# Edge stage of a graph block: ring groups released by the next product's first matmul, source indices copied by ScalarE

## The chip, the cores and the metric

The kernel runs on one core of one Trainium2 chip. The metric is the device time of one execution in microseconds (us); three runs of the kernel before were timed. All other times come from one execution taken by the hardware profiler. PE is TensorE's matmul, PEld its weight load, DVE is VectorE, ACT is ScalarE, POOL is GpSimd, SP is SyncE.

## The reference

A layer over 6,250 nodes of width 512 with 100,000 directed edges, sorted by destination. Cut to what matters here:

```
xn = layernorm(x)
# graph part: both sides scaled by 1/sqrt(degree)
msgs = (xn @ W)[src] * norm[:, None]
gnn  = leaky(segment_sum(msgs, dst) + b)
# linear attention, 16 heads of 32
q, k, v = relu(xn @ Wq), relu(xn @ Wk), xn @ Wv
kv   = sum over nodes of v (x) k per head;  ksum = sum of k
mix  = (q @ kv) / (q @ ksum) @ Wproj + bproj
x    = x + gnn + mix
x    = x + top-2 of 8 experts (silu(x @ W1) @ W2) of layernorm(x)
```

## The kernel before, in words

The program runs in stages, one after the other: the inputs and moments, the **edge stage**, then `mix`, `route` and `experts`. The change touches the edge stage alone (lines 1404 to 1597).

Before it, the normalised and scaled node rows have been written to a table in DRAM as two f16 halves. The edges, padded to 49 tiles of 16 x 128, lie in SBUF as columns `src_col` and `dst_col`. The edge stage does two things in one loop over 49 node tiles (`node_tiles`, two tiles for each turn of a hardware loop, buffers `b` 0 and 1): it sums the gathered rows of 2,048 edges into the accumulator `acc`, and it multiplies one tile of 128 node rows by the three 512x512 weights of q, k and v. The reference multiplies by W before the sum over edges; the kernel sums first and multiplies in `mix`.

Each engine runs its own copy of the loop, and semaphores tie them together:

- **POOL** (`gather`, lines 1442 to 1455) copies the tile's 16 columns of source indices into `src_now[b]` (line 1445) and issues 16 indirect DMAs (line 1452), four for each of the four groups of the `ring`. A gather into group g waits until `group_summed` says that the group was read in the tile before.
- **PE** (`tile`, lines 1493 to 1512) turns the 128 normalised rows (`turn`, line 1128 by way of line 128), then alternates: `sum_group` 0, the q product, `sum_group` 1, the k product, `sum_group` 2, the v product, `sum_group` 3, and four matmuls v x k (line 1510). `sum_group` (lines 1472 to 1491) runs once for each window of 128 destination nodes that the group's 512 edges reach. Each such pair of group and window is 8 matmuls (line 1486) of a one-hot matrix with gathered rows. After the windows of a group, a matmul of 2 by 2 zeros into a PSUM bank of its own, the marker (line 1490), increments `group_summed`. A product (`product`, line 132) is 12 matmuls (line 138): 4 chunks by 3 combinations of high and low parts.
- **DVE** builds the one-hot matrices, one pair ahead (line 1565), adds the sum of the pair before to `acc` (line 1553), makes the low part of the turned rows (line 1580), sums k (line 1586) and normalises the next tile's rows (line 1574).
- **ACT** makes the high part of the turned rows (line 1524), and takes q, k and v out of PSUM (lines 1527, 1532, 1534); it also issues the store of q.
- **SP** loads the node rows.

The number of windows of a group is read from `windows` at run time. As the destinations are sorted and denser at the start, a group has one window mostly at the start, and one or two at the end: four to six pairs for each tile, 245 in all.

`settle` is an increment of a semaphore that nobody waits for.

Of the kernel before, what the change touches and what calls it, by code (L numbers as in the profile page):

```python
# [36 lines left out]
P = 128  # L37
N, D = 6250, 512
# [3 lines left out]
C = D // P  # L42
# [3 lines left out]
GE = 4  # L46
NG = ET // GE
GPT = NG // NT
# [71 lines left out]
def rows_of(t):  # L120

    return LAST if isinstance(t, int) and t == NT - 1 else P
# [6 lines left out]
    return last  # L129


def product(pe, out, left, right, chunks=C, ready=None):

    for c in range(chunks):
        if ready:
            ready(c)
        for a, b in ((1, 0), (0, 1), (0, 0)):
            last = pe.matmul(out, left[a][:, c, :], right[b][:, c, :],  # L138
                             start=c == 0 and a == 1, stop=c == chunks - 1 and a + b == 0)
    return last  # L140


# [843 lines left out]
def build(nc, x, src, dst, w_gnn, b_gnn, w_qkv, w_proj, b_proj, w_gate, w1, w2, out):  # L986
# [7 lines left out]
    with everything:  # L994
        def sem(name):
            return everything.enter_context(nc.semaphore(name))
# [24 lines left out]
        src_col = sb("src_col", [P, ET], I32)  # L1021
# [4 lines left out]
        w_t = [sb(f"w_qkv_t{n}", [P, C, 3 * D], F32R) for n in ("hi", "lo")]  # L1026
# [3 lines left out]
        with scope:  # L1030
            sb, ps = sb_in(scope), ps_in(scope)
# [15 lines left out]
            zeros = sb("zeros_b", [P, P], BF16)  # L1047
# [40 lines left out]
            def settle(eng):  # L1088

                eng.sem_inc(turns, 1)  # L1090
# [314 lines left out]
        with scope:  # L1405
            sb, ps = sb_in(scope), ps_in(scope)
            ring = sb("gathered", [P, GPT, GE, 2, D], F16)
            src_now = [sb(f"src_now{b}", [P, GPT * GE], I32) for b in (0, 1)]
            one_hot = sb("one_hot", [P, 2, GE, P], F16)
            x_rows = [sb(f"x_rows_b{b}", [P, D], F32) for b in (0, 1)]  # L1410
            xn_t = [sb(f"xn_t{n}", [P, C, P], F32R) for n in ("hi", "lo")]
            q = sb("q", [P, D], F32)
            k = sb("k", [P, D], F32)
            zeros = sb("zeros_b2", [P, P], BF16)
            ps_turn = ps("ps_turn", [P, 512])
            ps_qv, ps_k, ps_kv = ps("ps_qv", [P, 512]), ps("ps_k", [P, 512]), ps("ps_kv", [P, 512])
            ps_sum = ps("ps_sum", [P, 2, 512])
            ps_mark = ps("ps_mark", [P, 512])

            landed = [sem(f"group_landed{g}") for g in range(GPT)]  # L1420
            src_copied, group_summed = sem("src_copied"), sem("group_summed")
# [3 lines left out]
            q_ready, k_ready, v_ready = sem("q_ready"), sem("k_ready"), sem("v_ready")  # L1425
# [3 lines left out]
            with nc.Block() as block:  # L1429
# [10 lines left out]
                @block.gpsimd  # L1440
                def _(pool):
                    def gather(t, b, j):
                        pool.wait_ge(group_summed, GPT * t + 1)
                        settle(pool)
                        pool.tensor_copy(src_now[b][:, :], src_col[:, bass.ds(GPT * GE * t, GPT * GE)]
                                         ).then_inc(src_copied, 1)
                        pool.wait_ge(src_copied, t + 1)
                        for g in range(GPT):
                            pool.wait_ge(group_summed, GPT * t + g + 1)
                            settle(pool)  # L1450
                            for e in range(GE):
                                pool.indirect_dma_start(  # L1452
                                    ring[:, g, e, :, :].rearrange("p a d -> p (a d)"), None, table,
                                    bass.IndirectOffsetOnAxis(src_now[b][:, g * GE + e:g * GE + e + 1], 0)
                                ).then_inc(landed[g], 16)

                    node_tiles(pool, gather)

                @block.tensor
                def _(pe):  # L1460
                    pe.sem_inc(group_summed, GPT)
                    pe.sem_inc(xn_turned, 2)
                    pe.wait_ge(zeros_set, 2)
                    pe.matmul(ps_kv[:, :], zeros[:, :], one_hot[:, 0, :, :].bitcast(BF16).rearrange("p e n -> p (e n)"),
                              start=True, stop=False, skip_group_check=True)

                    pe.matmul(ps_sum[:, 0, :], zeros[:, :], one_hot[:, 0, :, :].bitcast(BF16).rearrange("p e n -> p (e n)"),
                              start=True, stop=True).then_inc(pair_summed, 1)
                    pair = pe.alloc_register("pair")
                    pe.reg_mov(pair, 1)  # L1470

                    def sum_group(t, g):

                        at = GPT * t + g
                        first = pe.value_load(windows[0:1, 0, bass.ds(at, 1)], min_val=0, max_val=NT - 1)
                        end = pe.value_load(windows[0:1, 1, bass.ds(at, 1)], min_val=1, max_val=NT)
                        pe.wait_ge(landed[g], 16 * GE * t + 16 * GE)
                        settle(pe)
                        with pe.Fori(first, end):
                            now = pe.snap(pair, min_val=1, max_val=NG * NT)  # L1480
                            half = pe.snap(now % 2)
                            pe.wait_ge(one_hot_built, now)
                            settle(pe)
                            for e in range(GE):
                                for part in (0, 1):
                                    last = pe.matmul(ps_sum[:, half, :], one_hot[:, half, e, :], ring[:, g, e, part, :],  # L1486
                                                     start=e == 0 and part == 0, stop=e == GE - 1 and part == 1)
                            last.then_inc(pair_summed, 1)
                            pe.reg_add(pair, now, 1)
                        pe.matmul(ps_mark[0:2, 0:2], zeros[:, 0:2], zeros[:, 0:2], start=True, stop=True  # L1490
                                  ).then_inc(group_summed, 1)

                    def tile(t, b, j):
                        pe.wait_ge(xn_set, t + 1)
                        turn(pe, ps_turn, x_rows[b], ident[:, :]).then_inc(xn_turned, 1)
                        sum_group(t, 0)
                        pe.wait_ge(xn_lo_set, t + 1)
                        product(pe, ps_qv[:, :], xn_t, [w[:, :, 0:D] for w in w_t]).then_inc(q_ready, 1)
                        sum_group(t, 1)
                        product(pe, ps_k[:, :], xn_t, [w[:, :, D:2 * D] for w in w_t]).then_inc(k_ready, 1)  # L1500
                        sum_group(t, 2)
                        pe.wait_ge(q_set, t + 1)
                        product(pe, ps_qv[:, :], xn_t, [w[:, :, 2 * D:3 * D] for w in w_t]).then_inc(v_ready, 1)
                        sum_group(t, 3)

                        pe.wait_ge(k_set, t + 1)
                        pe.wait_ge(v_set, t + 1)
                        for c in range(C):
                            cols = slice(c * P, (c + 1) * P)
                            last = pe.matmul(ps_kv[:, cols], v[:, cols], k[:, cols], start=False, stop=False,  # L1510
                                             skip_group_check=True)
                        last.then_inc(kv_summed, 1)

                    node_tiles(pe, tile)
                    pe.matmul(ps_kv[:, :], zeros[:, :], one_hot[:, 0, :, :].bitcast(BF16).rearrange("p e n -> p (e n)"),
                              start=False, stop=True, skip_group_check=True).then_inc(kv_summed, 1)

                @block.scalar
                def _(act):
                    act.sem_inc(q_stored, 16)  # L1520

                    def tile(t, b, j):
                        act.wait_ge(xn_turned, t + 3)
                        act.copy(xn_t[0][:, :, :].rearrange("p c n -> p (c n)"), ps_turn[:, :]).then_inc(xn_hi_set, 1)
                        act.wait_ge(q_ready, t + 1)
                        act.wait_ge(q_stored, 16 * t + 16)
                        act.activation(q[:, :], ps_qv[:, :], ACT.Relu).then_inc(q_set, 1)  # L1527
                        act.wait_ge(q_set, t + 1)
                        act.dma_start(q_rows[bass.ds(t * P, P), :], q[:, :]).then_inc(q_stored, 16)
                        act.wait_ge(k_ready, t + 1)  # L1530
                        act.wait_ge(k_added, t + 1)
                        act.activation(k[:, :], ps_k[:, :], ACT.Relu).then_inc(k_set, 1)  # L1532
                        act.wait_ge(v_ready, t + 1)
                        act.copy(v[:, :], ps_qv[:, :]).then_inc(v_set, 1)  # L1534

                    node_tiles(act, tile)
                    act.wait_ge(q_stored, 16 * NT + 16)
# [95 lines left out]
```

## Time and profile before

| what | value |
|---|---|
| median of 3 runs | 2383.3 us |
| lowest and highest of them | 2382.19 and 2385.79 us |
| span of the profiled execution, first to last instruction | 2384.4 us |
| granted TensorE clock over the span | 0.936 |
| PE, DVE, POOL, ACT busy in the span | 1860.2, 1328.6, 1261.2, 598.6 us |
| first and last gather of the edge stage | 235.75 us, 1265.90 us |
| first matmul of the stage after | 1282.33 us |

For the profiled execution only its span is shown, no time of its own beside it; the span lies 1.1 us above the median of the runs and between their lowest and highest. Busy shares are means over stages with different limits, so the edge stage is read by itself, from 234 us to 1282 us. Matmuls are pipelined: the time from one matmul's start to the next one's is what it costs, not its listed duration.

### The profile page before, as it was taken

What the parts mean: (1) busy time and instruction counts of PE and PEld (TensorE: products, weight loads), DVE (VectorE), ACT (ScalarE), POOL (GpSimd) and SP (SyncE); (2) the same over time, 40 slices, a digit from 0 to 9 for tenths busy, and PEclk for the clock granted to TensorE, in tenths of its full rate; (3) what the DMA queues carried; (4) which work ended last, traced back from release to release, by engine and by line L of the source; (5) the groups of instructions that cost most, each with busy time, mean ns of one, the idle gap of its engine ahead of it and who ended that gap; (6) DMA issues with size and microseconds to landing.
All of it is one profiled execution on the core that took longest, in us unless ns stands there. A gap on an engine that the chain in (4) does not pass through costs nothing. (4 is left out here: it accounts for less than half of the span.)

```text
span 2384.4 us, 41438 instructions
## 1 busy us (share of the span) xinstructions
PE 1860.2 (78%) x9997; PEld 1316.8 (55%) x9998; DVE 1328.6 (56%) x2746; ACT 598.6 (25%) x1090; POOL 1261.2 (53%) x1269
## 2 busy tenths in 40 slices
PE   2770888899999999999997999998941999999200
PEld 1660455555555555555554777776631888878200
DVE  3788344444444444555555999998541444444454
ACT  0754111111111111111111222221631666656100
POOL 0221777777777777777773455554575111120476
PEclk9999999999999999999998999999975999999655
DMA  4306777777777777777774233332365566655687
GB/s 158 123 0 227 229 226 217 222 228 228 229 217 227 223 226 220 225 224 220 228 216 148 93 113 112 106 117 102 121 261 219 192 204 203 198 180 187 199 271 232
DMA packets 181009, 451.10 MB, mean 189 GB/s; under 512 B 24845, under 2 KB 25870, under 8 KB 180986
## 3 DMA queue, kind: packets, MB, share of 16 engines
q0 software_dynamic: 80128, 263.26, 37.2%
q1 hardware_dynamic: 80418, 149.13, 18.8%
q10 hardware_dynamic: 20440, 38.45, 4.4%
q8 instruction: 9, 0.15, 0.0%
q14 instruction: 14, 0.11, 0.0%
HBM read 339.11 MB, written 111.63 MB: 189 GB/s over the span
## 5 line engine op out<-in xcount | busy, mean ns | idle before, releaser
L1452 POOL DMA_INDIRECT gathered<-gather_table,src_now x784 | 749.6, 956 | 272.2 <-issue 224.2
L1486 PE MATMUL ps_sum<-gathered,one_hot 128*128 128x512 f16 x1952 | 458.1, 382 | 71.0 <-DMA gathered<-gather_table,src_now 48.9
L1565 DVE TENSOR_SCALAR one_hot<-iota,tile_start,dst_col 128x128 bf16 x976 | 247.2, 337 | 242.7 <-issue 242.6
L1486 PEld LDWEIGHTS ps_sum<-gathered,one_hot 128*128 x1952 | 175.8, 98 | 313.2 <-issue 130.3
L1553 DVE TENSOR_TENSOR acc<-acc,ps_sum x245 | 168.3, 687 | 279.8 <-PE ps_sum L1486 277.3
L138 PE MATMUL ps_qv<-w_qkv_thi,xn_tlo 128*128 128x512 f32 x392 | 165.0, 421 | 0.0
L138 PE MATMUL ps_qv<-w_qkv_thi,xn_thi 128*128 128x512 f32 x392 | 154.6, 394 | 0.0
L138 PE MATMUL ps_qv<-w_qkv_tlo,xn_thi 128*128 128x512 f32 x392 | 154.1, 393 | 0.0
L241 POOL TENSOR_TENSOR acc<-proj_t,g 128x512 f32 (+1 forms) x49 | 63.4, 1294 | 169.7 <-DVE g L359 169.7
L963 DVE TENSOR_TENSOR s_tlo<-s,s_thi 128x256 fp32r<-128x256 f32 x106 | 69.8, 663 | 132.5 <-ACT s_thi L927 132.5
L864 POOL DMA_INDIRECT chosen<-expert_rows,place_now x98 | 104.8, 1069 | 37.2 <-issue 21.6
L481 POOL DMA_INDIRECT sorted_rows<-acc,place x98 | 96.0, 980 | 49.8 <-issue 29.6
L976 DVE SCALAR_TENSOR_TENSOR x_e<-chosen,top_w,x_e 128x512 f32 (+1 forms) x98 | 73.9, 755 | 80.4 <-DMA chosen<-expert_rows,place_now 73.2
L128 PE MATMUL ps_x_e<-ident,rows 128*128 128x128 f32 x432 | 57.0, 276 | 75.4 <-DMA rows<-sorted_rows 75.4
L1527 ACT ACTIVATE q<-ps_qv 128x512 f32<-128x512 f32 x49 | 29.3, 597 | 296.8 <-PE ps_qv L138 296.8
L128 PEld LDWEIGHTS ps_x_e<-ident,rows 128*128 128x128 f32 x432 | 49.1, 142 | 75.8 <-DMA rows<-sorted_rows 75.8
L1534 ACT COPY v<-ps_qv 128x512 f32<-128x512 f32 x49 | 28.7, 586 | 245.3 <-PE ps_qv L138 245.3
L1532 ACT ACTIVATE k<-ps_k 128x512 f32<-128x512 f32 x49 | 29.3, 597 | 229.4 <-PE ps_k L138 229.4
L138 PEld LDWEIGHTS ps_qv<-w_qkv_thi,xn_thi 128*128 128x128 f32 x392 | 73.6, 188 | 17.4
L138 PE MATMUL ps_k<-w_qkv_thi,xn_tlo 128*128 128x512 f32 x196 | 82.5, 421 | 0.0
L138 PEld LDWEIGHTS ps_qv<-w_qkv_thi,xn_tlo 128*128 128x128 f32 x392 | 73.6, 188 | 14.3
L138 PEld LDWEIGHTS ps_qv<-w_qkv_tlo,xn_thi 128*128 128x128 f32 x392 | 74.0, 189 | 13.0
(308 smaller groups left out, 4261.3 us busy)
## 6 DMA issues: line engine op xcount, KB each, us to landing
rows<-sorted_rows SPq DMA_DIRECT2D x55, 512.0 KB, 3.7
expert_rows<-y SPq DMA_DIRECT2D x53, 512.0 KB, 3.0
gathered<-gather_table,src_now POOLq DMA_INDIRECT x784, 3.8
q_rows<-q ACTq DMA_DIRECT2D x49, 256.0 KB, 3.8
proj_rows<-q_rows SPq DMA_DIRECT2D x49, 256.0 KB, 2.8
x_rows<-acc SPq DMA_DIRECT2D x49, 256.0 KB, 2.0
x_e<-x_rows SPq DMA_DIRECT2D x49, 256.0 KB, 3.2
x_rows_b<-in_x SPq DMA_DIRECT2D x48, 256.0 KB
```

Of the source, the lines that this page charges most:

```text
L128: last = pe.transpose(out[:, c * P:(c + 1) * P], rows[:, c * P:(c + 1) * P], ident)
L138: last = pe.matmul(out, left[a][:, c, :], right[b][:, c, :], start=c == 0 and a == 1, stop=c == chunks - 1 and a + b == 0)
L241: pool.tensor_tensor(acc[:, t, :], x_rows[b][:, :], g[b % 2][:, :], ALU.add).then_inc(x2_set, 1)
L481: pool.indirect_dma_start(sorted_rows, bass.IndirectOffsetOnAxis(place[:, t, n:n + 1], 0), acc[:, t, :], None).then_inc(scattered, 16)
L864: pool.indirect_dma_start(chosen[n % 4][:, k, :], None, expert_rows, bass.IndirectOffsetOnAxis(place_now[n // 4][:, n % 4, k:k + 1], 0)).t ...
L963: dve.tensor_tensor(s_t[1][:, f, :], s[:, f, :], s_t[0][:, f, :].bitcast(F32), ALU.subtract).then_inc(s_lo_set, 1)
L976: dve.scalar_tensor_tensor(x2[:, t, :], chosen[b][:, k, :], top_w[:, k, bass.ds(t, 1)], x2[:, t, :], ALU.mult, ALU.add).then_inc(done, 1)
L1452: pool.indirect_dma_start(ring[:, g, e, :, :].rearrange("p a d -> p (a d)"), None, table, bass.IndirectOffsetOnAxis(src_now[b][:, g * GE + ...
L1486: last = pe.matmul(ps_sum[:, half, :], one_hot[:, half, e, :], ring[:, g, e, part, :], start=e == 0 and part == 0, stop=e == GE - 1 and pa ...
L1527: act.activation(q[:, :], ps_qv[:, :], ACT.Relu).then_inc(q_set, 1)
L1553: dve.tensor_tensor(acc[:, window, :], acc[:, window, :], ps_sum[:, before % 2, :], ALU.add).then_inc(pair_added, 1)
L1565: last = dve.tensor_scalar(one_hot[:, half, e, :], iota[:, :], start, dst_col[:, bass.ds(at * GE + e, 1)], ALU.add, ALU.is_equal)
```

## The change

Four edits:

1. The marker matmul and its PSUM bank go. `group_summed` is now incremented by the first matmul of what follows on PE: that of the q, k and v product for groups 0, 1 and 2 (a new argument `begun` of `product`), and the first of the four v x k matmuls for group 3.
2. POOL's copy of the source indices goes, with the wait and the `settle` ahead of it. POOL keeps its wait on `src_copied`.
3. ACT copies the indices instead: those of tile 0 at the start of the stage, those of tile t + 1 in tile t, after its wait for the turned rows and ahead of the copy that makes their high part.
4. Nothing else moves: the gathers, the ring of four groups, the sums and the products are as before.

```diff
-def product(pe, out, left, right, chunks=C, ready=None):
+def product(pe, out, left, right, chunks=C, ready=None, begun=None):
...
             last = pe.matmul(out, left[a][:, c, :], right[b][:, c, :],
                              start=c == 0 and a == 1, stop=c == chunks - 1 and a + b == 0)
+            if begun is not None and c == 0 and a == 1:
+                last.then_inc(begun, 1)
...
-            ps_mark = ps("ps_mark", [P, 512])
...
                     def gather(t, b, j):
-                        pool.wait_ge(group_summed, GPT * t + 1)
-                        settle(pool)
-                        pool.tensor_copy(src_now[b][:, :], src_col[:, bass.ds(GPT * GE * t, GPT * GE)]
-                                         ).then_inc(src_copied, 1)
                         pool.wait_ge(src_copied, t + 1)
...
-                        pe.matmul(ps_mark[0:2, 0:2], zeros[:, 0:2], zeros[:, 0:2], start=True, stop=True
-                                  ).then_inc(group_summed, 1)
...
-                        product(pe, ps_qv[:, :], xn_t, [w[:, :, 0:D] for w in w_t]).then_inc(q_ready, 1)
+                        product(pe, ps_qv[:, :], xn_t, [w[:, :, 0:D] for w in w_t], begun=group_summed).then_inc(q_ready, 1)
...
-                        product(pe, ps_k[:, :], xn_t, [w[:, :, D:2 * D] for w in w_t]).then_inc(k_ready, 1)
+                        product(pe, ps_k[:, :], xn_t, [w[:, :, D:2 * D] for w in w_t], begun=group_summed).then_inc(k_ready, 1)
...
-                        product(pe, ps_qv[:, :], xn_t, [w[:, :, 2 * D:3 * D] for w in w_t]).then_inc(v_ready, 1)
+                        product(pe, ps_qv[:, :], xn_t, [w[:, :, 2 * D:3 * D] for w in w_t], begun=group_summed).then_inc(v_ready, 1)
...
                             last = pe.matmul(ps_kv[:, cols], v[:, cols], k[:, cols], start=False, stop=False,
                                              skip_group_check=True)
+                            if c == 0:
+                                last.then_inc(group_summed, 1)
...
+                    def copy_src(t, b):
+                        act.copy(src_now[b][:, :], src_col[:, bass.ds(GPT * GE * t, GPT * GE)]).then_inc(src_copied, 1)
+
+                    copy_src(0, 0)
+
                     def tile(t, b, j):
                         act.wait_ge(xn_turned, t + 3)
+                        if rows_of(t) == P:
+                            copy_src(t + 1, 1 - b)
                         act.copy(xn_t[0][:, :, :].rearrange("p c n -> p (c n)"), ps_turn[:, :]).then_inc(xn_hi_set, 1)
```

## Rows read from the trace of the kernel before

**Rows 1.** Two stretches of the edge stage: us, each engine's busy us (count), clock, DMA share, GB/s.

```profile
235.00:750.00 515.00, 460.34 (x2114) 274.89 (x2113) 224.91 (x615) 57.39 (x97) 378.76 (x416) 1.00 0.75 224
980.00:1267.00 287.00, 279.01 (x1307) 165.00 (x1306) 150.16 (x425) 31.51 (x54) 211.70 (x232) 1.00 0.75 222
```

**Rows 2.** The gathers' line, 1452: durations in ns, then idle before them, by releaser.

```profile
L1452 POOL DMA_INDIRECT gathered<-gather_table,src_now x784: 942/947/1319, 235.7 to 1265.9; - x196
...
  issue: 224.2, 713
  POOL src_now L1445: 37.9, 45
  PE ps_mark L1490: 10.0, 26
```

**Rows 3.** Timeline, one boundary of tiles on POOL: start, length, what, idle before.

```profile
1013.05 0.97 POOL L1452 DMA_INDIRECT gathered<-gather_table,src_now  x1 [0.30 <-issue]
1014.02 0.20 POOL L1445 COPY src_now<-src_col 128x16 int32 x1
1015.07 0.97 POOL L1452 DMA_INDIRECT gathered<-gather_table,src_now  x1 [0.84 <-POOL src_now L1445]
```

**Rows 4.** Timeline, POOL: first copy, first gather, last gather of the stage.

```profile
234.55 0.20 POOL L1445 COPY src_now<-src_col 128x16 int32 x1 [49.01 <-PEq L1461]
235.75 1.22 POOL L1452 DMA_INDIRECT gathered<-gather_table,src_now  x1 [1.00 <-POOL src_now L1445]
...
1265.90 0.94 POOL L1452 DMA_INDIRECT gathered<-gather_table,src_now  x1 [0.30 <-issue]
```

**Rows 5.** Who waited for whom, 235 to 985 us: us in total, times, longest.

```profile
PE ps_sum L1486 <- DMA gathered<-gather_table,src_now: 48.9, 32, 5.9
```

**Rows 6.** The same, 985 to 1285 us; no gather is named there for PE.

```profile
PE ps_sum L1486 <- DVE one_hot L1565: 6.4, 6, 1.2
```

**Rows 7.** Timeline: group 0's last gather and sum in tile 35; last sum of tile 48.

```profile
977.08 0.94 POOL L1452 DMA_INDIRECT gathered<-gather_table,src_now  x1 [0.30 <-issue]
...
981.40 3.62 PE L1486 MATMUL ps_sum<-gathered,one_hot 128*128 128x512 f16 x16 [0.59 <-DVE one_hot L1565]
...
1278.00 1.90 PE L1486 MATMUL ps_sum<-gathered,one_hot 128*128 128x512 f16 x8
```

**Rows 8.** Timeline, PE around one marker: product, sum, marker, next product.

```profile
1014.37 0.40 PE L138 MATMUL ps_k<-w_qkv_thi,xn_thi 128*128 128x512 f32 x1
...
1014.61 1.90 PE L1486 MATMUL ps_sum<-gathered,one_hot 128*128 128x512 f16 x8
...
1016.44 0.08 PEld L1490 LDWEIGHTS ps_mark<-zeros_b 128*2 128x2 bf16 x1 [0.42 <-issue]
1016.44 0.16 PE L1490 MATMUL ps_mark<-zeros_b 128*2 128x2 bf16 x1
...
1016.53 0.51 PE L138 MATMUL ps_qv<-w_qkv_thi,xn_tlo 128*128 128x512 f32 x1
1016.64 0.19 PEld L138 LDWEIGHTS ps_qv<-w_qkv_tlo,xn_thi 128*128 128x128 f32 x1
...
1016.88 0.39 PE L138 MATMUL ps_qv<-w_qkv_tlo,xn_thi 128*128 128x512 f32 x1
```

**Rows 9.** Timeline: the last tile's boundary, a marker and the gather into its slot.

```profile
1259.36 0.16 PE L1490 MATMUL ps_mark<-zeros_b 128*2 128x2 bf16 x1
...
1262.14 0.95 POOL L1452 DMA_INDIRECT gathered<-gather_table,src_now  x1 [0.30 <-issue]
```

**Rows 10.** Timeline, tile 45: low part of the turned rows, q product's first matmul.

```profile
1195.28 0.69 DVE L1580 TENSOR_TENSOR xn_tlo<-ps_turn,xn_thi 128x512 fp32r<-128x512 f32 x1 [1.28 <-ACT xn_thi L1524]
...
1196.41 0.50 PE L138 MATMUL ps_qv<-w_qkv_thi,xn_tlo 128*128 128x512 f32 x1
```

**Rows 11.** Groups by line on ACT: busy us, mean ns, idle before.

```profile
L925 ACT ACT_TABLE_LOAD x53 | 68.0, 1283 | 2.1 <-issue 1.1
...
L1230 ACT ACTIVATE minus_mean<-sums 128x7 f32<-128x7 f32 x5 | 1.0, 209 | 0.2
```

## Prediction

> **What bounds the kernel now.** I read the two stretches of the edge stage first, then the gathers' own line, then the timeline around one tile boundary, and last who waited for whom. Tiles are counted from 0 to 48. The two stretches mislead on their own: PE is busy for 460.34 of 515 us early and 279.01 of 287 us late, POOL for 74% in both, and the granted clock is 1.00, the 2.4 GHz level [rows 1]. PE looks like the bound. The gathers' line says otherwise. A gather takes 0.947 us, and 713 of the 784 were preceded by idle time whose cause is only "issue", 224.2 us in total, that is 0.31 us each [rows 2]. So POOL issues a gather each 1.25 us and waits for nobody. The 26 gathers put down to the marker idled 10.0 us, 0.38 each [rows 2], hardly more than the 0.31 of the others; the marker is a wait in name alone. From its first gather to the end of the last POOL takes 1266.84 - 235.75 = 1031.1 us [rows 4], 21.0 us a tile, of which 16 x 1.25 = 20.0 are gathers.
>
> Who follows whom changes on the way. Up to 985 us PE waits 32 times for gathered rows, 48.9 us [rows 5]: POOL sets the pace. After it PE waits for no gather, only six times for DVE's one-hot matrices, 6.4 us [rows 6]. The two ends of this stretch show it too: in tile 35 PE sums group 0 at 981.40, 3.4 us after its fourth gather was issued (978.02), while the last group of all is summed at 1278.00, 11.2 us after the end of the last gather [rows 4, 7]. PE takes 296.6 us for those 13 3/4 tiles, 21.6 us each, against POOL's 21.0: later groups reach more windows, and the work for PE grows. So the stage is POOL's up to about tile 35 and PE's after it, and what is won on POOL counts only up to the tile at which PE takes over.
>
> **POOL without its copy.** At the boundary a gather ends at 1014.02, the copy runs 0.20, and the next gather starts at 1015.07, 0.84 after the copy's end [rows 3]. Anywhere else the gap is 0.30 [rows 2, 3]. The boundary costs 0.20 + 0.84 - 0.30 = 0.75 us (before rounding) more than a gap inside a tile, and this is what goes, 35 times up to tile 35: 26.2 us. The bounds: the 0.84 may belong in part to the boundary, its loop branch and its registers, rather than to the wait for the copy; then only the 0.20 goes, 7 us. Against that the copy starts at the instant the last gather ends, so the queue had finished its bookkeeping by then, and the group boundaries inside a tile have a wait and a semaphore increment too and show 0.30. I take 0.75. POOL's wait on `src_copied` stays but is met early: ACT copies tile t + 1's indices just after tile t's turn, and the same gather must wait for group 0 of tile t, which is summed after that turn. The first gather starts 1.2 us after the first copy [rows 4]; ACT's copy, its semaphore and the prelude of 0.30 still stand ahead of it, so I take 0.3 us of gain, between 0 and 0.9.
>
> **PE without its markers.** A group of one window starts at 1014.61, a product's spacing (0.23) after the product's last matmul at 1014.37; the marker starts at 1016.44 and the next product at 1016.53 [rows 8]. The 0.42 of "issue" ahead of the marker's weight load is not idle time of the array: eight matmuls need from 1014.61 to 1016.44. So the marker costs 0.09 to 0.10, and I take 0.095. It counts only where PE sets the pace, tiles 35 to 48, 56 markers. In some of these the time won is lost to DVE: after a group 3 of two windows, and partly after a group 2 of two, the next tile's first sum waits for its one-hots, which hang on an earlier sum and not on the marker (the six waits of rows 6 are such; about ten transitions in the timeline), and in a tile whose group 0 has two windows the low part is ready only just ahead of the product. I leave out 12 of 56: 44 x 0.095 = 4.2 us. Bounds: 0, if the sequencer's work between loop and product takes the marker's place, and 44 x 0.2 = 8.8, if the first product's weight load, exposed for 0.11 (its second matmul follows after 0.35 instead of 0.23 [rows 8]), slides under the group's last matmul as well.
>
> The row gives 0.095 for the marker. The Trainium skill's page "TensorE: Matmul & The Clock Gate", section "Back-to-back issue gap", puts a matmul of up to 64 columns at about 25 ns, or about 62 ns where the sequencer decodes in software. By 62 ns the markers give an estimated 2.7 us instead of 4.2, and the sum would be 29.2; the trace's spacing is the larger, and I use it.
>
> **The release comes later.** A marker ends 0.16 after its start; the product's first matmul, moved up by 0.09, ends some 0.51 after that same instant, so a slot is released 0.35 us later [rows 8]. Even where POOL comes nearest, at the last boundary, the gather into a slot starts 2.78 us after the marker [rows 9]. With POOL ahead by more, the last tiles' gathers will wait for slots, but a full ring does not hold PE: from release to data a group needs four gathers (5.0) and a landing (under 3.4 [rows 7]), 8.8 us with the 0.35, while PE has three other groups to work through, some 15 us. I cost it at nothing; the cover is those 6 us. Behind q's, v's and k's waits the release could be later still, but the products start right behind the marker now, so these are met.
>
> **ACT's copy.** Nearest row: 128x7 took 209 ns [rows 11]; I take 0.25 with its address, between 0.2 and 0.5. It stands ahead of the high part, and behind it wait DVE's low part and then the q product. In the tightest tiles after 985 us the low part ends 0.44 before the product starts (1195.97 to 1196.41) [rows 10]. 0.25 and the 0.095 by which the product moves up fit into that with 0.1 left. The other tiles of this stretch have more, and where group 0 has two windows DVE comes to the low part well after the high part is there. Cost nothing; without this cover, 0.25 x 14 = 3.5 us.
>
> **Sum.** 0.3 + 26.2 + 4.2 = 30.7 us. The crossing moves about two tiles forward, as POOL's 0.75 a tile exceeds PE's 0.38; that takes off what PE still waits there, under 1 us, and I leave it. The stages behind start at the stage's end and are shifted whole. The profiled span is 2384.4, so 2353.7; the median of the runs lies 1.1 lower: 2352.6 us.
>
> **The rivals.**
> - *Markers give nothing on PE, or ACT's copy eats it.* POOL's 26.5 remain, less up to 3.5: 2357 to 2360. For it: PE's waits on registers move from behind the marker to ahead of the product. Against: g0's product has a wait and g1's has none, and both start equally soon after their markers.
> - *The boundary keeps its gap.* Only the 0.20 goes: 7 + 0.3 + 4.2 = 11.5, so 2372; with half the gap kept (0.47 x 35 = 16.5), 2362.
> - *The load slides under the sum.* PE gains 0.2 for each marker: 26.5 + 8.8 = 35.3, so 2348. Against it: from product to group, another change of kind, the group's first matmul starts only when the product is through [rows 8]. The Trainium skill's page "TensorE: Matmul & The Clock Gate", section "Step-by-step: what each phase is for", says that weight loads are pulled ahead of matmuls in flight; inside a product the trace agrees (a load at 1016.64 under the matmul of 1016.53), at the change of kind it doesn't.
> - *No change*: POOL's gain would have to be lost behind tile 35's crossing, that is PE would have to bound from the start; the 48.9 us of waits [rows 5] speak against it. 2383.
> - *Slower: ACT reloads a table for the copy of integers.* Two loads a tile, 2 x 1.283 [rows 11], and 0.21 make the high part 2.8 later. Where group 0 has one window (34 of 49 tiles, counted by their 8 matmuls against 16 as in tile 35 [rows 7, 8]) the slack of about 0.4 is gone and PE loses 2.4: 82 us, against the 43 it could save on gathers (48.9 less the first wait's 5.9) and 196 x 0.095 = 19: 20 us slower, 2403. It decides from a delay of about 2.2 us. For it: the engine does load tables elsewhere, 53 times in one stage [rows 11]. Against it: copies and relus alternate in this stage with no load among them.
>
> **Chances.** Forecast 0.56 (its own range 2349 to 2356), markers without gain 0.17, boundary gap kept in part 0.11, load under the sum 0.08, no change 0.04, slower 0.04. 0.2%, 4.8 us, is about what a measurement of this kernel can tell from no change. Faster holds the first four, 0.92; same 0.04; slower 0.04. The range takes the forecast, the first and third rival and half of the second: 2346 to 2363.
>
> **What would show it.** The gap between POOL's gathers across a tile boundary: 0.30 if right, 0.84 or so if the gap is the boundary's. The first matmul of the stage after near 1251.6 instead of 1282.33. Products that start where the markers did, with the same first spacing of 0.35. PE without waits for gathers from about tile 33 on, and POOL waiting for released slots in the last tiles only. ACT's copy at 0.2 us, and no q product starting late behind the low part. The prediction is wrong if PE's pace after tile 35 isn't about 21.3 us a tile, or POOL's before it isn't about 20.3.

## The result and the profile after

| what | before | after |
|---|---|---|
| median of 4 runs | 2384.11 us | 2345.63 us |
| lowest and highest | 2382.19 and 2385.79 us | 2343.57 and 2348.75 us |
| span of the profiled execution | 2384.4 us | 2347.1 us |
| first and last gather | 235.75 and 1265.90 us | 235.18 and 1229.23 us |
| first sum of tile 35 | 981.40 us | 954.73 us |
| first matmul of the stage after ("stage end") | 1282.33 us | 1244.92 us |

The ratio is 0.9838, 95% interval 0.9826 to 0.985: 38.5 us faster, where 30.7 was forecast. The time lies 0.4 us below the low end of the range; the same kernel measured again gave 2346.53, just inside it, so the 0.4 alone says little, and which term was mis-sized is read from the traces below. The granted clock over the span is 0.936 in both kernels.

The stage ends 37.41 us earlier, and the span is 37.3 shorter: what follows the stage is only shifted. The 37.41 split at tile 35, where PE takes over from POOL (its first sum there starts 3.4 us after the end of the group's fourth gather before, 3.5 after): 981.40 - 954.73 = 26.67 are won up to its first sum, 1278.00 - 1240.88 less those 26.67 = 10.45 from there to the last sum, and 0.29 behind the last sum (4.33 to the stage end before, 4.04 after).

Two stretches of the edge stage after, to be read like [rows 1]: us, then busy us and count of PE, PEld, DVE, ACT and POOL, granted clock, DMA share and GB/s.

```profile
235.00:985.00 750.00, 672.58 (x3133) 423.68 (x3133) 354.97 (x975) 90.22 (x183) 570.02 (x591) 1.00 0.78 232
985.00:1230.00 245.00, 234.54 (x1110) 146.06 (x1108) 134.51 (x380) 28.94 (x58) 186.19 (x194) 1.00 0.77 229
```

POOL's busy share has risen from 74% to 76% although it does less: its gaps went. The gathers' own line, which answers to [rows 2] (durations in ns, then the idle time before them by what ended it):

```profile
L1449 POOL DMA_INDIRECT gathered<-gather_table,src_now x784: 949/954/1467, 235.2 to 1229.2; - x196
  issue: 274.9, 739
  PE ps_qv L138: 8.8, 29
```

The 45 gathers that followed the copy have no counterpart (the 274.9 of "issue" hold 50 us ahead of the first gather, outside the stage). The waits put down to the products' first matmuls are 0.30 each, the gap of any other gather. POOL's timeline at the boundary from tile 34 to tile 35, against [rows 3]:

```profile
945.24 0.95 POOL L1449 DMA_INDIRECT gathered<-gather_table,src_now  x1 [0.30 <-issue]
946.50 0.95 POOL L1449 DMA_INDIRECT gathered<-gather_table,src_now  x1 [0.30 <-issue]
```

Of the 1.05 us from one gather's end to the next one's start across tiles 0.30 are left, and so at all 48 boundaries. The start and the end of POOL's work, against [rows 4]:

```profile
233.91 0.20 ACT L1520 COPY src_now<-src_col 128x16 int32<-128x16 int32 x1 [4.55 <-PEq L1094]
...
235.18 1.22 POOL L1449 DMA_INDIRECT gathered<-gather_table,src_now  x1 [49.95 <-issue]
...
1229.23 0.95 POOL L1449 DMA_INDIRECT gathered<-gather_table,src_now  x1 [0.31 <-issue]
```

From first to last gather POOL needs 994.05 us instead of 1030.15. Who waited for whom from 235 to 985 us (us in total, times, longest), against [rows 5]: PE still waits for gathers, and for DVE's low part a little at a time.

```profile
PE ps_sum L1483 <- DMA gathered<-gather_table,src_now: 44.9, 31, 2.2
...
PEld ps_qv L138 <- DVE xn_tlo L1584: 4.6, 11, 0.4
```

From 985 to 1250 us, against [rows 6], no gather holds PE, and DVE's one-hot matrices hold it 2.0 us more than before. The six waits stand where the group 3 ahead had two windows; PE now reaches them without a marker, and six markers are worth 6 x 0.29 = 1.7 of the 2.0:

```profile
PE ps_sum L1483 <- DVE one_hot L1569: 8.4, 6, 1.7
```

The timeline around one group, against [rows 8]. The product's weight load starts at 906.44, under the group's last matmul, and nothing stands between group and product:

```profile
904.91 1.90 PE L1483 MATMUL ps_sum<-gathered,one_hot 128*128 128x512 f16 x8
...
906.44 0.19 PEld L138 LDWEIGHTS ps_qv<-w_qkv_thi,xn_tlo 128*128 128x128 f32 x1
906.47 0.58 PE L138 MATMUL ps_qv<-w_qkv_thi,xn_tlo 128*128 128x512 f32 x1
...
906.88 0.39 PE L138 MATMUL ps_qv<-w_qkv_tlo,xn_thi 128*128 128x512 f32 x1
```

I measure from the group's start to the product's second matmul, since the first one is listed at 906.47, before the group's eight matmuls can be through (904.91 and eight times 0.215 make 906.63): 1016.88 - 1014.61 = 2.27 before [rows 8], 906.88 - 904.91 = 1.97 now. Groups 1 and 2 from tile 35 on and groups 0 of one window show the same: the marker cost PE 0.29 to 0.30, not 0.095. Tile 35's first sum, the last sum of all and the stage end, against [rows 7]:

```profile
954.73 3.62 PE L1483 MATMUL ps_sum<-gathered,one_hot 128*128 128x512 f16 x16
...
957.54 0.68 DVE L1584 TENSOR_TENSOR xn_tlo<-ps_turn,xn_thi 128x512 fp32r<-128x512 f32 x1
...
958.27 0.19 PEld L138 LDWEIGHTS ps_qv<-w_qkv_thi,xn_tlo 128*128 128x128 f32 x1 [0.41 <-DVE xn_tlo L1584]
...
1240.88 1.90 PE L1483 MATMUL ps_sum<-gathered,one_hot 128*128 128x512 f16 x8
...
1244.92 1.10 PE L250 MATMUL ps_a_turned<-k_sum,ones 128*128 128x512 f32 x2 [1.03 <-PEq L1430]
```

From tile 35 on PE takes (1240.88 - 954.73) / 13.75 = 20.81 us a tile, before 21.57. In this tile, whose group 0 has two windows, the product waits 0.41 for DVE's low part: there most of what the marker cost is given to DVE.

### The profile page after: what moved, and what is told of

Read it like the earlier page. It is cut to its first block and busy times, and to the rows that moved or that the text cites. A ratio compares the mean times of both kernels' runs of the same rounds, so it can differ in the third digit from the quotient of the medians.

```text
span 2347.1 us, 40949 instructions
## 1 busy us (share of the span) xinstructions
PE 1805.5 (77%) x9801; PEld 1315.1 (56%) x9802; DVE 1330.8 (57%) x2746; ACT 603.9 (26%) x1139; POOL 1257.8 (54%) x1220
## 5 line engine op out<-in xcount | busy, mean ns | idle before, releaser
L1449 POOL DMA_INDIRECT gathered<-gather_table,src_now x784 | 756.4, 965 | 288.6 <-issue 274.9
L138 PE MATMUL ps_qv<-w_qkv_thi,xn_tlo 128*128 128x512 f32 x392 | 172.2, 439 | 0.0
```

The source lines that it names most:

```text
L138: last = pe.matmul(out, left[a][:, c, :], right[b][:, c, :], start=c == 0 and a == 1, stop=c == chunks - 1 and a + b == 0)
L1449: pool.indirect_dma_start(ring[:, g, e, :, :].rearrange("p a d -> p (a d)"), None, table, bass.IndirectOffsetOnAxis(src_now[b][:, g * GE + ...
```

## The experiments

The theory after the result: POOL's part is as forecast, and the excess is PE's, because a marker costs 0.29 for each group. The rivals: POOL gained more than its boundary; the later release or the copy on ACT moved something; another wait fell away. Whole times of these kernels scatter by 2 to 5 us, part of it behind the stage (the span from the stage end on is 1102.1 in before, 1099.8 to 1104.4 in the first four kernels below), so I read the stage end beside the ratio.

**One edit alone: no marker, POOL copies.** The changed kernel with POOL's copy back and none on ACT.

```diff
+                        pool.wait_ge(group_summed, GPT * t + 1)
+                        settle(pool)
+                        pool.tensor_copy(src_now[b][:, :], src_col[:, bass.ds(GPT * GE * t, GPT * GE)]
+                                         ).then_inc(src_copied, 1)
                         pool.wait_ge(src_copied, t + 1)
...
-                    copy_src(0, 0)
...
-                        if rows_of(t) == P:
-                            copy_src(t + 1, 1 - b)
```

> Edits 1 alone: no marker, the release by the next product's first matmul; POOL keeps its copy of the indices. Theory A (the marker cost PE 0.29 us for each group, not 0.095, because weight loads on both sides of it ran bare): POOL sets the pace to the end, as PE's lag of 11.2 us behind the last gather shrinks at 0.85 us a tile to its floor of about 3.5; so 6 to 8 us faster than before, 2376 to 2378. Rival B (the marker is worth 0.095 as predicted, and the gain beyond the sum came from POOL, whose four pauses of 2.0 us are gone after the change): about 4 us faster, 2380, and the first product's second matmul 2.2 us after the group's start instead of 1.97.

Measured: 2382.01 us, 10 runs from 2375.39 to 2386.57, ratio 0.9987 (0.9976 to 0.9999); the stage ends at 1279.30, 3.0 us earlier. PE's timeline, and who waited from 985 to 1285 us:

```profile
1219.90 5.15 PE L1487 MATMUL ps_sum<-gathered,one_hot 128*128 128x512 f16 x16 [2.98 <-DMA gathered<-gather_table,src_now]
...
1270.72 1.90 PE L1487 MATMUL ps_sum<-gathered,one_hot 128*128 128x512 f16 x8
...
1272.69 0.39 PE L138 MATMUL ps_qv<-w_qkv_tlo,xn_thi 128*128 128x512 f32 x1
...
1279.30 1.10 PE L250 MATMUL ps_a_turned<-k_sum,ones 128*128 128x512 f32 x2 [1.25 <-PEq L1430]
```

```profile
PE ps_sum L1487 <- DMA gathered<-gather_table,src_now: 4.5, 3, 3.0
```

The spacing is 1.97, so PE does gain 0.3 for each group. But POOL keeps its pace of 21 us a tile, and a PE that could go at 20.8 catches up with it: it waits for gathers again after 985 us, 4.5 us in all, and sums group 0 of tile 46 3.5 us behind POOL's fourth gather once more. The longest of these waits, 2.98 at 1219.90, is not POOL's pace: that group's fourth gather had ended at 1213.83, 6.1 us before, where 3.4 was enough in tile 35 [rows 7], so its rows landed late. After that idle time TensorE's granted clock is 0.50, the 1.2 GHz level, and the sum is listed with 5.15 instead of 3.62, 1.5 us more (us, then busy us and count of PE, PEld, DVE, ACT and POOL, granted clock, DMA share and GB/s):

```profile
1219.90:1222.50 2.60, 2.60 (x7) 0.94 (x8) 0.00 (x0) 0.00 (x0) 1.99 (x3) 0.50 0.87 269
```

So PE ends 9.5 us behind the last gather, where Theory A had it fall to 3.5, and the 6 to 8 expected were missed: 3.0 of the possible 11 arrive. The late landing and the half clock behind it cost some 4 us of this one execution; whether the ten runs all have them isn't known. What settles for A is the spacing of 1.97, not the time. Without POOL's part the markers are worth little.

**The other edits alone: ACT copies, markers stay.** The kernel before with edits 2 and 3.

```diff
-                        pool.wait_ge(group_summed, GPT * t + 1)
-                        settle(pool)
-                        pool.tensor_copy(src_now[b][:, :], src_col[:, bass.ds(GPT * GE * t, GPT * GE)]
-                                         ).then_inc(src_copied, 1)
...
+                        if rows_of(t) == P:
+                            copy_src(t + 1, 1 - b)
```

> Edits 2 and 3 alone: ACT copies the indices, the markers stay with their signal. Theory A: POOL gains 0.75 us at each boundary, which counts up to about tile 35, and PE keeps its old pace behind it: 26 to 28 us faster, 2356 to 2358; PE ends about 20 us behind the last gather. Rival B: POOL's side carries the surplus, 33 to 35 us faster, 2349 to 2351.

Measured: 2357.4 us (2356.24 to 2359.79), ratio 0.989 (0.9873 to 0.9906); the stage ends at 1256.58, 25.75 us earlier, where the prediction's terms for it, 0.3 + 26.2, make 26.5. PE's timeline at the end of the stage, and POOL's waits from 985 to 1260 us:

```profile
1247.43 1.90 PE L1482 MATMUL ps_sum<-gathered,one_hot 128*128 128x512 f16 x8
1249.26 0.16 PE L1486 MATMUL ps_mark<-zeros_b 128*2 128x2 bf16 x1
1249.35 0.50 PE L138 MATMUL ps_qv<-w_qkv_thi,xn_tlo 128*128 128x512 f32 x1
1249.69 0.39 PE L138 MATMUL ps_qv<-w_qkv_tlo,xn_thi 128*128 128x512 f32 x1
...
1256.58 1.10 PE L248 MATMUL ps_a_turned<-k_sum,ones 128*128 128x512 f32 x2 [1.25 <-PEq L1429]
```

```profile
POOL gathered L1448 <- PE ps_mark L1486: 17.4, 19, 1.6
```

The spacing is 2.26 again. POOL now runs so far ahead that 19 of its gathers stand 17.4 us behind a marker (19 x 0.30 = 5.7 of it is the gap that any gather has), and after 985 us PE waits for no gather: POOL's gain is used up where PE sets the pace. From here to the changed kernel it is edit 1 alone, and of it, by the next experiment and the last, the marker and not the release: 1256.58 - 1244.92 = 11.66 us. The two parts alone give 3.0 and 25.75, together 37.4: 8.7 more than their sum, because each engine's gain counts only where the other isn't in the way.

**A marker that nobody reads.** The changed kernel with the marker back after the windows, without its increment.

```diff
+            ps_mark = ps("ps_mark", [P, 512])
...
+                        pe.matmul(ps_mark[0:2, 0:2], zeros[:, 0:2], zeros[:, 0:2], start=True, stop=True)
```

> The changed kernel with the marker matmul put back behind each group, with no semaphore: the release stays with the next product. Theory A: the marker alone gives back what PE won, 10 to 12 us slower than the changed kernel, 2356 to 2358, equal to the kernel with edits 2 and 3 alone within 2 us, so that the later release costs nothing. Rival B: 4 us slower than the changed kernel.

Measured: 2362.1 us (2357.91 to 2363.29), ratio 0.9903 (0.9886 to 0.992); stage end 1257.24, 0.7 later than in the second experiment. The whole time is 4.7 us above that one's; the stage explains 0.7 of it, and the rest lies outside it and stays unexplained. The timeline on PE and PEld:

```profile
1043.18 1.90 PE L1484 MATMUL ps_sum<-gathered,one_hot 128*128 128x512 f16 x8 [1.04 <-DVE one_hot L1571]
...
1045.01 0.08 PEld L1488 LDWEIGHTS ps_mark<-zeros_b 128*2 128x2 bf16 x1 [0.42 <-issue]
...
1045.11 0.50 PE L138 MATMUL ps_qv<-w_qkv_thi,xn_tlo 128*128 128x512 f32 x1
...
1045.44 0.39 PE L138 MATMUL ps_qv<-w_qkv_tlo,xn_thi 128*128 128x512 f32 x1
```

Spacing 2.26 without any semaphore: the 0.29 is the matmul itself and its place in the stream, not the signal or its reader.

**A wide marker.** The same matmul with 128 weight columns instead of 2, still 2 moving columns.

```diff
+                        pe.matmul(ps_mark[:, 0:2], zeros[:, :], zeros[:, 0:2], start=True, stop=True)
```

> As the run before, but the marker loads 128 weight columns instead of 2 (still 2 moving columns). If it is the narrow weight load that does not slide under the matmul ahead of it (A1), the marker now starts when the group's stream ends and little is left: 2 to 4 us slower than the changed kernel, 2348 to 2350. If it is the short matmul that hides no load behind it, or any change of kind (A2), the time is that of the run before, 2356 to 2358, or half of the way.

Measured: 2350.49 us (2347.14 to 2351.26), ratio 0.9855 (0.9839 to 0.9872); stage end 1246.70. The timeline on PE and PEld:

```profile
1042.20 1.90 PE L1484 MATMUL ps_sum<-gathered,one_hot 128*128 128x512 f16 x8
...
1043.72 0.10 PEld L1488 LDWEIGHTS ps_mark<-zeros_b 128*128 128x128 bf16 x1
1043.94 0.17 PE L1488 MATMUL ps_mark<-zeros_b 128*128 128x2 bf16 x1
1043.94 0.19 PEld L138 LDWEIGHTS ps_k<-w_qkv_thi,xn_tlo 128*128 128x128 f32 x1
...
1044.28 0.40 PE L138 MATMUL ps_k<-w_qkv_tlo,xn_thi 128*128 128x512 f32 x1
```

The time alone can't tell the narrow load (2348 to 2350) from half of the way to the run before (2351 to 2352); the trace can. Here the 0.29 comes apart. A sum of 16 matmuls is listed with 3.62 and one of 8 with 1.90, so a matmul streams for (3.62 - 1.90) / 8 = 0.215, and eight for 1.72. This group's stream ends at 1043.92; the wide load starts 0.20 before that, the marker's matmul right at it, and the spacing is 2.08. The two-column load of the kernel above started 0.11 after the stream's end (1045.01 against 1043.18 + 1.72 = 1044.90). So 0.18 of the 0.29 came from a load that didn't slide under the sum, and 0.11 stay; the product's own load, at 1043.94, has only a two-column matmul to hide behind. It isn't this group alone: counted from the last matmul's own start and 0.215, the narrow load starts 0.09 after the stream's end at 195 of the 196 markers of the kernel before, and the wide one 0.21 to 0.22 ahead of it at all 196. The wide load made the cheaper marker; none is cheaper still.

**The changed kernel again**, with no edit, beside the next three.

> The changed kernel once more, beside the runs it is compared with. All theories: 2343 to 2349.

Measured: 2346.53 us (2344.39 to 2348.85), ratio 0.9845 (0.9828 to 0.9861); stage end 1244.51.

**ACT's copy behind the cast.** It no longer stands ahead of the high part.

```diff
-                        if rows_of(t) == P:
-                            copy_src(t + 1, 1 - b)
                         act.copy(xn_t[0][:, :, :].rearrange("p c n -> p (c n)"), ps_turn[:, :]).then_inc(xn_hi_set, 1)
+                        if rows_of(t) == P:
+                            copy_src(t + 1, 1 - b)
```

> The changed kernel with ACT's copy of the indices behind the copy that makes the high part, instead of ahead of it. If ACT's copy is hidden as forecast (cost nothing): the same within 3 us, 2343 to 2349. Rival: the 0.2 us ahead of the high part and so of the q product is on PE's path in the late tiles: 2 to 4 us faster, and the products that wait for the low part start earlier.

Measured: 2347.22 us (2346.22 to 2348.61), ratio 0.9844 (0.9827 to 0.986); stage end 1245.36. No difference: the copy (0.20 us) is hidden where it was put.

**DVE's work moved ahead of the last group's one-hots.** The six waits for one-hots suggested that DVE's k sum and normalising should come earlier.

```diff
-                        for g in range(1, GPT):
+                        for g in range(1, GPT - 1):
                             sum_group(t, g)
...
+                        sum_group(t, GPT - 1)
```

The second kernel moves only the k sum.

> The changed kernel with two DVE steps moved: the sum of k and the normalising of the next tile's rows stand ahead of the last group's one-hots instead of behind them. Theory: at the turn of late tiles PE waits for the next one-hots, which stand behind these two (0.68 and 0.54 us), 1.25 us after a last group of two windows (6 times after tile 35) and 0.4 after others (5 times); without them PE gains up to 9.5 us after tile 35, but no more than the 7 us by which it lags behind POOL's last gather above the floor of 3.5: 5 to 7 us faster than the changed kernel, 2338 to 2341. Rival: what holds the next sum is PE's own sequencer (two register loads for each group): no change, 2343 to 2349.

> Only the sum of k moved ahead. Theory: half of it, 0.68 us at the six turns after two windows and 0.4 at others: 3 to 5 us faster than the changed kernel. Rival: no change.

Measured: 2346.42 us (2344.86 to 2347.23), ratio 0.984 (0.9823 to 0.9856), stage end 1242.26; and 2347.53 us (2346.74 to 2349.88), ratio 0.9845 (0.9829 to 0.9862), stage end 1246.22. The stage of the first ends 2.7 us earlier than the changed kernel's, the whole time isn't shorter, and 2338 to 2341 was missed. Its timeline behind a group 3 of one window:

```profile
1114.51 1.90 PE L1483 MATMUL ps_sum<-gathered,one_hot 128*128 128x512 f16 x8
...
1115.98 0.98 DVE L1569 TENSOR_SCALAR one_hot<-iota,tile_start,dst_col 128x128 bf16 x4 [1.41 <-issue]
...
1117.14 0.60 PE L128 MATMUL ps_turn<-ident,x_rows_b 128*128 128x128 f32 x4
...
1117.88 0.33 PEld L1483 LDWEIGHTS ps_sum<-gathered,one_hot 128*128 x3 [0.38 <-issue]
```

The next tile's one-hots are complete at 1116.96, and its sum still starts only at 1117.88, after 0.38 of "issue" on PE: 3.37 us after group 3's start, as before the change (1109.35 - 1105.98) and after it (1078.25 - 1074.88). So behind a group 3 of one window DVE isn't what keeps that distance. Behind one of two windows it is, in part: at the six such boundaries from tile 35 on, group 3's start to the next sum's takes 6.01 to 6.64 in the changed kernel and 5.62 to 6.10 here, 2.9 us less together, and PE's waits for one-hots fall from 8.4 us to:

```profile
PE ps_sum L1483 <- DVE one_hot L1569: 6.5, 8, 1.1
```

That is the whole gain of this stage, about half of what was expected. In the second kernel these six boundaries are 1.8 us shorter; its stage ends late all the same, because its gathers took 3.2 us longer up to tile 35. From tile 35's first sum to the last sum the changed kernel takes 286.15 and 286.78 (run again), the first of the two 283.20 and the second 284.51.

**PE's register loads earlier.** The two window bounds of the next tile's group 0 are read into registers ahead of group 3, on top of the DVE edit.

```diff
+                    def hold(at):
+                        for kept, value in zip(held, load_ends(at)):
+                            pe.reg_mov(kept, value)
...
+                        if g == 0:
+                            first = pe.snap(held[0], min_val=0, max_val=NT - 1)
+                            end = pe.snap(held[1], min_val=1, max_val=NT)
+                        else:
+                            first, end = load_ends(at)
+                        if g == GPT - 1 and rows_of(t) == P:
+                            hold(at + 1)
```

> The kernel with the two DVE steps moved ahead, and PE reads the window bounds of the next tile's group 0 into registers before group 3 instead of after the turn. Theory: the first sum after the turn is held by PE's own register loads, since with and without the marker it starts 3.37 us after group 3's start; then that distance falls to about 3.0, PE ends some 3 to 5 us earlier than with the DVE steps alone, down to its floor behind POOL, 2341 to 2344. Rival: something else holds it, the distance stays 3.37, 2344 to 2349.

Measured: 2347.71 us (2344.05 to 2350.3), ratio 0.9839 (0.9823 to 0.9854); stage end 1242.01. PE's timeline at the same place:

```profile
1115.04 1.90 PE L1500 MATMUL ps_sum<-gathered,one_hot 128*128 128x512 f16 x8
...
1117.67 0.60 PE L128 MATMUL ps_turn<-ident,x_rows_b 128*128 128x128 f32 x4
...
1118.10 0.38 PE L1500 MATMUL ps_sum<-gathered,one_hot 128*128 128x512 f16 x1
```

3.06 instead of 3.37; the seven boundaries behind a group 3 of one window come down from 3.37 to 3.76 us to 3.06 to 3.55. There the distance was held by PE's own reads of `windows`, and that is why a marker behind such a group 3 cost nothing; behind one of two windows the one-hots hid it. The stage is hardly shorter than without this edit, and 2341 to 2344 was missed. Of 2.3 us won at the boundaries 1.3 are lost again between group 0 and group 1 (PE's waits for DVE's low part grow from 1.2 to 2.0 us, and DVE's one-hots for group 1 come late in tiles 36 and 38), 1.0 arrives at the last sum (282.21 us after tile 35's first, 283.20 without the edit), and tile 35 itself began 0.7 later. PE waits for no gather in this stretch.

**The release 2.1 us later.** The signal moves from the product's first matmul to its third from the end.

```diff
-            if begun is not None and c == 0 and a == 1:
+            if begun is not None and c == chunks - 1 and a == 1:
```

> The changed kernel with the release of groups 0 to 2 moved on, from the first matmul of a product to the first of its last three: 2.1 us later. If a released slot has the cover that the prediction named (6 us in a full ring): the same within 3 us, 2343 to 2349, with POOL waiting for slots in the last tiles. Rival: the release is on the path somewhere: 2 us or more slower for each tile in which it is, at least 10 us in all.

Measured: 2344.78 us (2343.36 to 2348.13), ratio 0.9831 (0.9814 to 0.9848); stage end 1244.55. The same as the changed kernel, and POOL's gaps between gathers sum to 238.8 us against 238.6: the moment of release is off the path. The waits for slots that were expected in the last tiles didn't come. No kernel of these is measurably faster than the changed one.

## Why the prediction missed, point by point

- **POOL without its copy: right at the boundary, and lucky in the sum.** 0.75 us at each boundary went; the gap that is left is 0.30. 26.67 us are won up to tile 35, where 0.3 + 26.2 were forecast, and edits 2 and 3 alone bring the stage end 25.75 earlier. From the first gather to the fourth of tile 35 POOL takes 26.24 less, of which the 35 boundaries make 26.18. Two things that the prediction didn't have cancel: three pauses of 2.04 us went, 5.2 us, and the gathers up to there took 543.5 us instead of 538.4, 5.1 more (see the last section). The first gather comes 0.57 earlier instead of 0.3, but that is no more than the start of the stage scatters by: in the second experiment it comes at 234.55, and from the first copy to it there are 1.27 now, 1.20 before. POOL's pace is 994.05 / 48.94 = 20.31 us a tile, as forecast.
- **PE without its markers: the step that failed.** The prediction said "eight matmuls need from 1014.61 to 1016.44. So the marker costs 0.09 to 0.10, and I take 0.095." Eight matmuls need 1.72, as [rows 7, 8] together already held (3.62 for 16, 1.90 for 8): up to 1016.33. So 0.11 ahead of the marker was an idle array, behind it the product's first load lay bare for another 0.1, and the marker cost 0.29 in all. The rival "the load slides under the sum" had the right mechanism, but priced it at 0.2, as it counted the load and the marker and not the 0.11 ahead. So the term of 4.2 us measured 10.74, 44 x 0.2 = 8.8 was no upper bound, and the range's low end, 2346, stood too high.
- **The number of markers that count was nearly right, for reasons only in part those given.** Of the 42 groups 0, 1 and 2 from tile 35 on, 38 give 0.29; 4 are groups 0 of two windows and give 0.10, as DVE's low part is late there. Group 3 gives nothing but at the very end of the stage: after two windows (6 of 13 boundaries) the one-hots hold the next sum, as predicted, and after one window (7 of 13) PE's reads of `windows` do, which the prediction didn't have. 38 x 0.29 + 4 x 0.10 + 0.29 = 11.7, where the step from the second experiment to the changed kernel measures 11.66, or 12.3 counted from the first gather of each (234.55 and 235.18). From before to after the same stretch measures 10.45 + 0.29 = 10.74. Added up tile by tile, the stretches from a group to its product are 11.58 us shorter; 0.92 are lost again between a product and the sum behind it (0.25 and 0.21 of it in tiles 36 and 41, the rest in amounts under 0.05), and 0.21 between group 3 and the next tile's first sum. What causes these small losses was not tested.
- **The Trainium skill's rule and the trace.** "Against it: from product to group, another change of kind, the group's first matmul starts only when the product is through" was the wrong reason against the load sliding. After the change the product's load at 906.44 starts 0.19 before the group's stream ends (904.91 + 1.72 = 906.63), from f16 to f32. The Trainium skill's page "TensorE: Matmul & The Clock Gate", section "Step-by-step: what each phase is for", says that weight loads are pulled ahead of matmuls in flight; here the trace agrees, and with the wide marker too (0.20 before the stream's end). The two-column load of the marker is the exception (0.11 after it).
- **Back-to-back issue gap.** By the figure of the Trainium skill's page "TensorE: Matmul & The Clock Gate", section "Back-to-back issue gap", 62 ns, the markers would have been worth an estimated 2.7 us; the spacings measure 0.29 for each, and the measurement decides.
- **The release later, and ACT's copy: nothing, as forecast.** The release 2.1 us later and the copy behind the cast both change nothing that these runs can tell; the copy takes 0.204 us, 0.25 was taken. No table load came, so the slower rival is out.
- **The crossing stayed at tile 35**, instead of moving two tiles forward: PE gained as much a tile (21.57 to 20.81) as POOL (0.75). PE's pace was forecast at 21.3. For the same reason the waits for slots that were forecast for POOL's last tiles didn't come: 20.31 against 20.81 us leaves it little lead. They are there where the markers stay.

## What to carry to other kernels

Here a tiny matmul in a stream cost 0.29 us, three times its own spacing of 0.09: read such a cost from the start of the work before it to the second matmul after it, and take the stream's end from the difference of two lengths of the same work, not from where the next instruction starts. When two engines take turns as the bound, price a saving on one with the other's saving made: here 3.0 and 25.75 alone became 37.4 together. An upper bound has to hold every gap around the instruction that goes, or it is none.

## What the runs showed that was not expected

- A weight load of 128x2 bf16 started 0.11 us after the end of the f16 stream ahead of it, one of 128x128 bf16 0.20 before it (both as counted above). Why the narrow one isn't pulled forward was not tried further.
- With POOL's copy in place four gathers stand behind a pause of 2.04 us, one every 208 gathers; in the kernel before for instance this one, on POOL's timeline:

```profile
1206.53 0.94 POOL L1452 DMA_INDIRECT gathered<-gather_table,src_now  x1 [2.04 <-issue]
```

  After the change no gap is that long, but the median gather takes 954 ns instead of 947, and all 784 take 756.4 us instead of 749.6: 6.8 more, against the 4 x 1.74 = 7.0 that the pauses had cost above a gap of 0.30. Whether the one replaces the other stays open.
